# A linear-attention block with a block-quantised FFN on one core: new load order at the start, a new instruction order on five engines, and a last chunk that accumulates onto x1 in PSUM

## The chip, the core and the metric

The kernel runs on one core of a Trainium2 chip (trn2). The metric is the device time of one execution in microseconds, the median of several runs. The profiled execution is one run more, with every instruction recorded.

The engines are named as in the profile. PE is TensorE's matrix multiply and PEld its weight load, DVE is VectorE, ACT is ScalarE, POOL is GpSimd. SP is SyncE, which here only issues DMAs. A q behind a name stands for the sequencer of that engine.

## The reference

The input x is [2, 2048, 256] in f32. There are two sub-blocks, each with a residual and a LayerNorm behind it:

```python
# attention: linear, 16 heads of 16
qkv = x @ Wqkv.T + bqkv
q, k = elu(q * scale) + 1, elu(k * scale) + 1
k_cumsum, kv_cumsum = cumsum(k), cumsum(k * v)           # over the tokens
y = q * kv_cumsum / clip(sum_over_head(q * k_cumsum), 1e-3)
x1 = layernorm(x + y @ Wproj.T + bproj)
# FFN: both operands of both products block-quantised
h = gelu(bq(x1) @ bq(w_fc).T + b_fc)                     # 256 -> 1024
out = layernorm(x1 + bq(h) @ bq(w_pr).T + b_pr)          # 1024 -> 256
```

`bq` takes blocks of 32 along the contracted dimension, finds the largest magnitude of each, and rounds the block to 3 mantissa bits below that magnitude's power of two. Wqkv is [768, 256], w_fc [1024, 256], w_pr [256, 1024].

## The kernel before

The tokens are cut into 8 chunks of 512 tokens (4 tiles of 128), and the two batch rows alternate: chunk n is row n % 2, because the running sums of a row go from chunk to chunk. Chunk n's FFN runs interleaved with the attention of chunk n + 1.

Nothing is scheduled at run time. Each of the five engines has one list of operations, written out by hand call by call with the semaphore waits between, so an operation that waits holds up all that follow on its engine. The calls that the text names:

- SP (L242 to L373) issues the weight loads, then `load(n)` (x of a chunk, 512 KB), `turn_xq(n)` (one DMA transposition of the quantised x1 of a chunk), `turn_hq(n, t)` (one of a quantised h tile) and `store(n)` (512 KB). All are on one queue. ScalarE's queue carries the small bias loads and Wproj.
- TensorE (L2084 on). `project(n, a, c, ps)` makes one of the q, k, v halves, 4 matmul instructions in f32 (L2118). `denominators(n)` sums over heads; `project_out(n, g)` adds the output projection and its bias onto x, which ScalarE's `x_to_bank(n, g)` has copied to a PSUM bank (L771). `up(n, t, half)` makes half a tile of h: a bias matmul, then two (L2167, L2169). `down_bias(n, t)` and `down(n, t)` make the second FFN product of a tile, 1 and 8 matmuls, in the PSUM bank `dbank` (L2174, L2179). `transpose_xq_half` and `transpose_hq` turn xq and hq on TensorE for the last chunk.
- VectorE. `feature`, `multiply_kv`, the scans `sum_k` and `sum_kv`, `attention_out` (y, L1290). `stats_1`, `aggregate_1`, `mean_var_1` are the first LayerNorm's statistics, `stats_2` and so on the second's. For each h tile: `h_max` (largest magnitude of each block, L1231), `h_power`, `copy_h_power` (the power into PSUM, L1350), and `quantise_h` (L1244). `x_max`, `x_power`, `copy_x_power`, `quantise_x` are the same of x1. `residual_2(n, t)` adds x1 to the finished product of a tile (L1353). `w_max(0)` to `quantise_w(1)` quantise the weights at the start.
- GpSimd. `q_times_ksum`, `q_times_kvsum`, the small `rstd` and `shift` operations of the LayerNorms, `h_factor` and `x_factor`, and `round_h(n, t)` (h times the factor, rounded by the write to f16, L421) and `round_x`.
- ScalarE. The copies out of PSUM, relu and exp of the features, `gelu` (L763), `norm_1`, `norm_2`.

The chain of a quantised h tile crosses three engines, for instance (VectorE, GpSimd, GpSimd, VectorE):

```python
block_max(h_amax[:, t], h[:, t] ...)                       # h_max, then h_power
grid_factor(h_inv[:, t], h_pow[:, t], s_hinv)              # h_factor, L403
tensor_tensor(h_round[:, t % 2], h[:, t], h_inv[:, t], mult)   # round_h, L421
times_power(hq[:, t], h_round[:, t % 2], h_pow_ps[:, t])   # quantise_h, L1244
```

The last chunk's order differs: it has no next chunk to hide behind. Its first LayerNorm and x quantisation go by pairs of tiles (`PAIR[0]`, `PAIR[1]`), its second LayerNorm too, and its output is stored tile by tile. TensorE's list there is, for each tile t, `transpose_hq(7, t)`, `down_bias(7, t)`, `down(7, t)`; VectorE adds x1 with `residual_2(7, t)` and takes `stats_2` from that.

The bias rows that `project_out`, `up` and `down_bias` multiply by ones are made at the start: VectorE splits each f32 bias into three bf16 parts (L1221 to L1228), and nine small DMAs of SP bring them into rows.

## Time and profile before

| | us |
|---|---|
| median of 3 runs | 260.1 (259.67 to 260.75) |
| the profiled execution's own time | 259.58 |
| its span from first to last instruction | 257.5 |
| PE busy | 232.9 (90%) |
| DVE busy | 221.8 (86%) |
| ACT busy | 159.1 (62%) |
| POOL busy | 154.2 (60%) |

The span is what the trace covers, and the 2.1 us between it and the execution's own time lie outside. The page of the profile cuts the span into 40 slices and gives for each the busy share of each engine and the granted clock of TensorE; its groups of instructions give the mean of one; further views give the busy time of any stretch, the instructions in order of time with what they waited for, and the DMAs with the time from issue to landing.

### The profile page before, as it was taken

To read this page: it belongs to the slowest core of one execution; us is meant where nothing else is said; L and a number is where in the kernel's file an instruction comes from. 1 tells how busy PE (TensorE), PEld (TensorE's weight loads), DVE (VectorE), ACT (ScalarE), POOL (GpSimd) and SP (SyncE) were. 2 spreads that over 40 slices of the span, in tenths; PEclk is the share of its full clock that TensorE was granted. 3 is DMA by queue.
4 is the path that set the end of the run, shared out by engine and by line. 5 is a ranking of instruction groups with operands and counts; after the bars stand their busy time and mean duration, and the time that the engine had idled before them with its cause. 6 is when DMAs were issued, how large, how long until landed. Compare 5 with 4: busy or idle time off the path is not lost.

```text
span 257.5 us, 3489 instructions
## 1 busy us (share of the span) xinstructions
PE 232.9 (90%) x1192; PEld 143.3 (56%) x1204; DVE 221.8 (86%) x497; ACT 159.1 (62%) x262; POOL 154.2 (60%) x159
## 2 busy tenths in 40 slices
PE   7989899999989997999899997999899989876870
PEld 7536645665567555465576556565476535553350
DVE  1399799799998999699999998779899899988872
ACT  2662466875657762786669762797366935753833
POOL 1057357585558853398549664476547865985952
PEclk9999999999999999999999998899999999999997
DMA  5950200025502732035602743027801334253022
GB/s 148 357 150 3 76 7 1 3 41 141 102 4 44 192 91 43 0 62 148 159 0 41 163 130 37 0 42 179 149 0 37 64 73 114 41 96 110 0 81 81
DMA packets 49472, 20.68 MB, mean 80 GB/s; under 512 B 38960, under 2 KB 49200, under 8 KB 49456
## 3 DMA queue, kind: packets, MB, share of 16 engines
q1 hardware_dynamic: 47824, 20.20, 33.2%
q10 hardware_dynamic: 1632, 0.27, 0.6%
q8 instruction: 9, 0.15, 0.2%
q14 instruction: 7, 0.06, 0.1%
HBM read 7.35 MB, written 4.19 MB: 45 GB/s over the span
## 4 chain that ended last, share of the span: by engine, by line
PE 44%; DVE 27%; DMA 13%; ACT 6%; POOL 5%; issue 3%; SPq 0%; ACTq 0%; POOLq 0%; DVEq 0%
PE abank L2118 10%; PE hbank L2169 9%; DMA xqT<-xq 9%; PE bbank L2140 9%; DVE vbank L1231 5%; PE bbank L2125 4%; DVE ksum L1275 4%; PE hbank L2167 3%; DVE vbank L1295 3%; DVE hq L1244 3%; PE bbank L2131 3%; DMA Wqkv_sb<-in_L_attn_Wqkv_dram 2%; PE dbank L2179 2%; POOL x_round L415 2%; DVE qf L1268 2%
## 5 line engine op out<-in xcount | busy, mean ns | idle before, releaser
L2118 PE MATMUL abank<-xT,WqkvT 128*128 128x512 f32 x176 | 82.2, 596 | 0.1
L421 POOL TENSOR_TENSOR h_round<-h,h_inv 128x1024 f16<-128x1024 f32 x32 | 60.9, 1904 | 2.0
L763 ACT ACTIVATE h<-hbank 128x512 f32<-128x512 f32 x64 | 37.6, 599 | 26.6 <-PE hbank L2169 26.1
L1231 DVE TENSOR_REDUCE vbank<-h 128x32 f32<-128x1024 f32 (+1 forms) x34 | 43.5, 1281 | 5.7 <-ACT h L763 5.6
L2118 PEld LDWEIGHTS abank<-xT,WqkvT 128*128 128x128 f32 x176 | 31.4, 190 | 27.7 <-issue 22.9
L2169 PE MATMUL hbank<-w_fcT,xqT 128*128 128x512 bf16 x128 | 38.9, 386 | 6.7 <-DMA xqT<-xq 5.7
L756 ACT ACTIVATE expz<-abank,zbias_neg 128x512 f32<-128x512 f32 x30 | 20.6, 687 | 29.0 <-PE abank L2118 28.9
L2179 PE MATMUL dbank<-w_prT,hT 128*128 128x256 bf16 x256 | 33.2, 273 | 1.7 <-ACT hT L795 1.4
L2179 PEld LDWEIGHTS dbank<-w_prT,hT 128*128 128x128 bf16 x256 | 24.5, 98 | 13.2 <-issue 7.3
L2140 PE MATMUL bbank<-WprojT,y 128*128 128x256 f32 x128 | 31.7, 380 | 0.0
L383 POOL TENSOR_TENSOR qk<-qf,ksum 128x512 f32<-128x512 f32 x16 | 20.3, 1274 | 15.5 <-DVE ksum L1275 9.4
L386 POOL TENSOR_TENSOR num<-qf,kvsum 128x512 f32<-128x512 f32 x16 | 21.1, 1329 | 10.7 <-DVE kvsum L1280 10.4
L2140 PEld LDWEIGHTS bbank<-WprojT,y 128*128 128x128 f32 x128 | 21.8, 190 | 5.3 <-issue 0.6
L1244 DVE TENSOR_TENSOR hq<-h_round,vbank 128x1024 bf16<-128x1024 f16 x32 | 21.7, 680 | 2.1 <-POOL h_round L421 1.9
L403 POOL TENSOR_SCALAR h_inv<-h_pow 128x32 uint16<-128x32 uint16 x32 | 7.0, 218 | 22.9 <-DVE h_pow L1235 21.1
L759 ACT ACTIVATE expz<-expz 128x512 f32<-128x512 f32 x32 | 20.2, 630 | 0.8
L2167 PE MATMUL hbank<-bias_rows,ones_k 128*128 128x512 bf16 x52 | 20.2, 388 | 0.4 <-ACT xqT L790 0.3
L1275 DVE TENSOR_TENSOR_SCAN ksum<-vbank,ksum,kf 128x512 f32<-128x512 f32 x16 | 20.4, 1276 | 0.1
L1280 DVE TENSOR_TENSOR_SCAN kvsum<-vbank,kvsum,kv 128x512 f32<-128x512 f32 x16 | 19.7, 1241 | 0.0
L2169 PEld LDWEIGHTS hbank<-w_fcT,xqT 128*128 128x128 bf16 x128 | 12.7, 99 | 12.1 <-issue 1.8
L775 ACT ACTIVATE x<-bbank,shift,rstd 128x256 f32<-128x256 f32 x32 | 15.6, 563 | 6.0 <-POOL shift L394 5.9
L428 POOL TENSOR_TENSOR h_round<-h,w_inv 128x2048 f16<-128x2048 f32 x2 | 7.3, 3627 | 18.0 <-DVE w_inv L1239 18.0
(107 smaller groups left out, 378.6 us busy)
## 6 DMA issues: line engine op xcount, KB each, us to landing
x_sb<-in_L_attn_x_dram SPq DMA_DIRECT2D x8, 512.0 KB, 4.0
out_dram<-o_sb SPq DMA_DIRECT2D x7, 512.0 KB, 3.1
h<-in_L_ffn_w_fc_dram SPq DMA_DIRECT2D x1, 1024.0 KB, 9.7
h<-in_L_ffn_w_proj_dram SPq DMA_DIRECT2D x1, 1024.0 KB, 11.1
Wqkv_sb<-in_L_attn_Wqkv_dram SPq DMA_DIRECT2D x3, 256.0 KB, 6.3
out_dram<-o_sb SPq DMA_DIRECT2D x4, 128.0 KB, 1.7
hT<-hq SPq DMA_TRANSPOSE x28, 3.1
Wproj_sb<-in_L_attn_Wproj_dram ACTq DMA_DIRECT2D x1, 256.0 KB, 7.2
```

The lines of the kernel that those rows point to most:

```text
L386: nc.gpsimd.tensor_tensor(num[:, c], qf[:, c], kvsum[:, n % 2, c], ALU.mult).then_inc(s_num, 1)
L421: nc.gpsimd.tensor_tensor(h_round[:, t % 2].rearrange("p (g j) -> p g j", j=BLOCK_K), h[:, t].rearrange("p (g j) -> p g j", j=BLOCK_K), h_ ...
L756: nc.scalar.activation(expz[:, a, c], ps[:, :], ACT.Relu, bias=zbias_neg[:, row:row + 1], scale=-1.0).then_inc(s_relu[a], 1)
L763: nc.scalar.activation(h[:, t, half * HALF:(half + 1) * HALF], hbank[half][:, :], ACT.Gelu).then_inc(s_h, 1)
L1231: nc.vector.tensor_reduce(dst, src, AX_X, ALU.max, apply_absolute_value=True).then_inc(done, 1)
L1244: return nc.vector.tensor_tensor(dst.rearrange("p (g j o) -> p g j o", j=pairs, o=2), src.rearrange("p (g j o) -> p g j o", j=pairs, o=2), ...
L1275: nc.vector.tensor_tensor_scan(ksum[:, b, c], one.broadcast_to([P, TOK]), kf[:, c], ksum[:, b, c, TOK - 1:TOK], ALU.mult, ALU.add).then_in ...
L2118: last = nc.tensor.matmul(ps[:, :], WqkvT[:, k, e * P:(e + 1) * P], xT[:, k], start=(k == 0), stop=(k == CC - 1))
L2140: last = nc.tensor.matmul(dst, y[:, c, t * P:(t + 1) * P], WprojT[:, c], start=False, stop=(c == CC - 1), skip_group_check=True)
L2167: nc.tensor.matmul(hbank[half][:, :], ones_k[:, :], bias_rows[:, cols], start=True, stop=False)
L2169: last = nc.tensor.matmul(hbank[half][:, :], xqT[:, t, c], w_fcT[:, c, cols], start=False, stop=(c == CC - 1))
L2179: last = nc.tensor.matmul(down_ps, hT[:, slot, c], w_prT[:, c], start=False, stop=(c == HC - 1))
```

## The change

Four parts.

1. At the start SP asks for w_fc as the third load, ahead of Wqkv's q and v parts. ScalarE's queue loads bqkv as six rows of 128 (in place of 768 single elements), which TensorE transposes and VectorE copies, and Wproj ahead of the bias columns. VectorE runs `w_max(0)` ahead of the split of the biases. TensorE makes both k projections before it turns the q and v weights.
2. Last chunk: ScalarE copies x1 to the two banks `bbank` that the projection used. `down_onto_x1(t)`, the bias matmul and the eight others, accumulates onto it, and `residual_2(7, t)` goes; statistics and `norm_2_tile` read the banks.
3. The last tile of the last chunk is rounded by VectorE in place of GpSimd; its factor is copied to PSUM first.
4. The lists of all five engines are in a new order throughout, with the waits that the new order needs.

The diff, cut to its core. First two PSUM regions and SP's list:

```diff
+        h_inv_ps = vbank[:, 200:200 + 1 * HB].rearrange("p (k g) -> p k g", g=HB)
+        r2_last = [bbank[1 - t // 2][:, (t % 2) * C:(t % 2 + 1) * C] for t in range(TILES)]
...
             sp.dma_start(Wqkv_sb[:, 2:4], Wqkv_d[:, 2:4]).then_inc(s_wk, 16)
+            sp.dma_start(w_fc_sb, w_fc.rearrange("(e p) c -> p e c", p=P)).then_inc(s_wfc, 16)
             sp.dma_start(Wqkv_sb[:, 0:2], Wqkv_d[:, 0:2]).then_inc(s_wq_in, 16)
             sp.dma_start(Wqkv_sb[:, 4:6], Wqkv_d[:, 4:6]).then_inc(s_wv, 16)
-            sp.dma_start(w_fc_sb, w_fc.rearrange("(e p) c -> p e c", p=P)).then_inc(s_wfc, 16)
...
+            sp.wait_ge(s_seed, 4)
+            load(3)
             sp.wait_ge(s_hq, 1)
             turn_hq(0, 0)
             sp.wait_ge(s_hq, 2)
             turn_hq(0, 1)
-            load(3)
...
+            sp.wait_ge(s_seed, 8)
+            load(5)
             sp.wait_ge(s_hq, 9)
             turn_hq(2, 0)
...
             sp.wait_ge(s_hq, 15)
             turn_hq(3, 2)
+            sp.wait_ge(s_o, 3)
+            store(2)
             sp.wait_ge(s_hq, 16)
             turn_hq(3, 3)
-            store(2)
             sp.wait_ge(s_xq, 5)
             turn_xq(4)
             sp.wait_ge(s_hq, 17)
             turn_hq(4, 0)
-            sp.wait_ge(s_o, 4)
-            store(3)
             sp.wait_ge(s_hq, 18)
             turn_hq(4, 1)
             sp.wait_ge(s_hq, 19)
             turn_hq(4, 2)
             load(7)
+            store(3)
             sp.wait_ge(s_hq, 20)
             turn_hq(4, 3)
             sp.wait_ge(s_xq, 6)
```

GpSimd, in the last chunk:

```diff
             rstd_1(PAIR[1])
+            pool.wait_ge(s_xexp, 8)
+            x_factor(PAIR[0])
             pool.wait_ge(s_rs1, 9)
             shift_1(PAIR[1])
-            pool.wait_ge(s_xexp, 8)
-            x_factor(PAIR[0])
             pool.wait_ge(s_xinv, 8)
             round_x(7, PAIR[0])
...
             round_h(7, 2)
+            shift_2(ALL)
             pool.wait_ge(s_hexp, 32)
             h_factor(7, 3)
-            pool.wait_ge(s_hinv, 32)
-            round_h(7, 3)
```

ScalarE, its loads and its part of the last chunk:

```diff
-                act.dma_start(bqkv_sb[:, :], bqkv.rearrange("(e p) -> p e", p=P)).then_inc(s_bqkv, 16)
+            act.dma_start(bqkv_rows[:, :], bqkv.rearrange("(e p) -> e p", p=P)).then_inc(s_bqkv, 16)
+            act.dma_start(Wproj_sb[:, :, :], Wproj.rearrange("(e p) c -> p e c", p=P)).then_inc(s_wproj, 16)
...
+            def x1_to_bank(g):
+                nc.scalar.copy(bbank[1 - g][:, :], x1[:, (CHUNKS - 1) % 2, 2 * g:2 * g + 2].rearrange("p t c -> p (t c)")).then_inc(s_x1_bank, 1)
...
             norm_1(7, PAIR[1])
+            x1_to_bank(0)
             act.wait_ge(s_xqT_ps, 2)
             copy_xqT_half(7, 0, abank[1])
             act.wait_ge(s_h_ps, 57)
             gelu(7, 0, 0)
             act.wait_ge(s_h_ps, 58)
             gelu(7, 0, 1)
+            x1_to_bank(1)
```

VectorE, the new functions, the start and the last chunk:

```diff
+            def copy_h_factor(t, k):
+                nc.vector.tensor_copy(h_inv_ps[:, k], h_inv[:, t]).then_inc(s_hinv_bank, 1)
+
+            def round_h_vector(t, k):
+                nc.vector.tensor_tensor(h_round[:, t % 2].rearrange("p (g j) -> p g j", j=BLOCK_K),
+                                        h[:, t].rearrange("p (g j) -> p g j", j=BLOCK_K),
+                                        h_inv_ps[:, k].unsqueeze(2).broadcast_to([P, HB, BLOCK_K]), ALU.mult).then_inc(s_hround_v, 1)
...
+            dve.wait_ge(s_bq_ps, 1)
+            bias_terms()
+            dve.wait_ge(s_wfc, 16)
+            w_max(0)
+            dve.wait_ge(s_bias, 48)
+            split_biases()
+            dve.wait_ge(s_w_amax, 1)
+            w_power(0)
             dve.wait_ge(s_z[1], 1)
             feature(0, 1, 0, abank[1])
-            dve.wait_ge(s_wfc, 16)
-            w_max(0)
...
             quantise_h(6, 2)
             dve.wait_ge(s_st1, 8)
             aggregate_1(PAIR[0])
-            dve.wait_ge(s_proj, 16)
-            stats_1(PAIR[1])
-            dve.wait_ge(s_mv1, 8)
-            mean_var_1(PAIR[0])
+            copy_h_power(6, 3)
             dve.wait_ge(s_o, 6)
             dve.wait_ge(s_down, 25)
             residual_2(6, 0)
...
             quantise_h(6, 3)
+            dve.wait_ge(s_proj, 16)
+            stats_1(PAIR[1])
+            dve.wait_ge(s_down, 26)
+            residual_2(6, 1)
...
+            dve.wait_ge(s_xpow, 8)
+            dve.wait_ge(s_xround, 8)
+            quantise_x(PAIR[0])
             dve.wait_ge(s_x1, 9)
             x_max(7, PAIR[1])
...
+            dve.wait_ge(s_hinv, 32)
+            copy_h_factor(3, 0)
+            copy_h_power(7, 3)
+            dve.wait_ge(s_hinv_bank, 1)
+            round_h_vector(3, 0)
+            dve.wait_ge(s_hround_v, 1)
+            quantise_h(7, 3)
             dve.wait_ge(s_down, 30)
-            residual_2(7, 1)
+            stats_2_last(PAIR[0])
```

TensorE, the new functions, one place of the start and the end of its list:

```diff
+            def transpose_biases():
+                nc.tensor.transpose(dbank[:, 0:E], bqkv_rows[:, :], ident[0:E, 0:E]).then_inc(s_bq_ps, 1)
...
+            def down_onto_x1(t):
+                slot = (4 * (CHUNKS - 1) + t) % HT
+                nc.tensor.matmul(r2_last[t], ones_k[:, :], bias_rows[:, HID + C:], start=False, stop=False, skip_group_check=True)
+                for c in range(HC):
+                    last = nc.tensor.matmul(r2_last[t], hT[:, slot, c], w_prT[:, c], start=False, stop=(c == HC - 1), skip_group_check=True)
+                last.then_inc(s_down, 1)
...
+            transpose_rec(0, 1)
+            transpose_w_fc(1)
             pe.wait_ge(s_brow, 144)
             pe.wait_ge(s_seed, 1)
             pe.wait_ge(s_y, 2)
             project_out(0, 0)
...
             pe.wait_ge(s_hq, 31)
-            transpose_hq(7, 2, abank[0])
-            pe.wait_ge(s_r2, 30)
-            down_bias(7, 2)
+            transpose_hq(7, 2, abank[1])
             pe.wait_ge(s_hT[0], 176)
-            down(7, 2)
             pe.wait_ge(s_hq, 32)
-            transpose_hq(7, 3, abank[0])
-            pe.wait_ge(s_r2, 31)
-            down_bias(7, 3)
+            transpose_hq(7, 3, abank[1])
+            down_onto_x1(2)
             pe.wait_ge(s_hT[1], 176)
-            down(7, 3)
+            down_onto_x1(3)
```

## Rows read from the trace of the kernel before

**Rows 1.** Busy time by stretch: PE, PEld, DVE, ACT, POOL, then granted clock, DMA, GB/s.

```profile
152.00:180.00 28.00, 26.68 (x126) 16.31 (x126) 23.19 (x55) 18.50 (x30) 16.23 (x18) 0.94 0.39 83
208.00:230.00 22.00, 18.65 (x104) 11.81 (x103) 21.73 (x53) 11.93 (x20) 16.08 (x16) 1.00 0.39 80
```

**Rows 2.** TensorE in order of time, two of its waits: start, us, what, wait before.

```profile
102.91 0.59 PE L2169 MATMUL hbank<-w_fcT,xqT 128*128 128x512 bf16 x2 [1.76 <-DMA xqT<-xq]
158.49 0.59 PE L2169 MATMUL hbank<-w_fcT,xqT 128*128 128x512 bf16 x2 [1.32 <-DMA xqT<-xq]
```

**Rows 3.** Busy time, the 4 us behind the second of these waits.

```profile
159.00:163.00 4.00, 4.00 (x15) 2.08 (x14) 2.09 (x3) 2.62 (x4) 1.49 (x2) 0.57 0.00 0
```

**Rows 4.** SP's queue in order of time around `turn_xq(4)` and `turn_xq(5)`.

```profile
151.48 0.58 SPq L270 DMA_DIRECT2D out_dram<-o_sb  x1
153.09 1.29 SPq L262 DMA_TRANSPOSE xqT<-xq  x1
...
178.12 0.58 SPq L259 DMA_DIRECT2D x_sb<-in_L_attn_x_dram  x1
...
182.48 2.31 SPq L262 DMA_TRANSPOSE xqT<-xq  x1
```

**Rows 5.** The tile xqT, the one transposition issued at 153.09: time to landing.

```profile
DMA to landing us min/median/max: 5.1/5.1/5.1
```

**Rows 6.** DMA issues on the page: count, KB each, median us to landing.

```profile
out_dram<-o_sb SPq DMA_DIRECT2D x7, 512.0 KB, 3.1
h<-in_L_ffn_w_fc_dram SPq DMA_DIRECT2D x1, 1024.0 KB, 9.7
...
Wqkv_sb<-in_L_attn_Wqkv_dram SPq DMA_DIRECT2D x3, 256.0 KB, 6.3
...
bias_rows<-b_part SPq DMA_DIRECT2D x6, 0.5 KB, 6.7
xqT<-xq SPq DMA_TRANSPOSE x6, 3.5
```

**Rows 7.** The start in order of time.

```profile
2.83 1.11 SPq L248 DMA_DIRECT2D h<-in_L_ffn_w_fc_dram  x1
...
9.41 0.17 DVE L1223 CAST b_part<-b_rest 128x12 bf16<-128x12 f32 x1
...
12.83 2.28 DVE L1231 TENSOR_REDUCE vbank<-h 128x64 f32<-128x2048 f32 x1
...
14.71 0.60 SPq L256 DMA_DIRECT2D bias_rows<-b_part  x1
...
24.35 0.55 DVE L1287 RECIPROCAL rec<-den 128x64 f32<-128x64 f32 x1
...
28.30 0.27 PE L2138 MATMUL bbank<-bias_rows,ones_k 128*128 128x256 bf16 x1 [1.10 <-ACT bbank L771]
```

**Rows 8.** The chain that ended last, the transposes of half of w_fc.

```profile
25.87 0.45 PE hbank L2185 x8
```

**Rows 9.** The end in order of time.

```profile
228.05 0.74 DVE L1295 BATCH_NORM_STATS2 vbank<-bbank 128x6 f32<-128x256 f32 x2
...
232.59 0.68 DVE L1231 TENSOR_REDUCE vbank<-x 128x16 f32<-128x512 f32 x1
...
248.14 1.05 PE L2179 MATMUL dbank<-w_prT,hT 128*128 128x256 bf16 x8 [0.38 <-ACT hT L795]
...
251.46 0.42 DVE L1353 TENSOR_TENSOR r<-dbank,x 128x256 f32<-128x256 f32 x1 [0.58 <-PE dbank L2179]
```

**Rows 10.** Groups of instructions by shape: count, busy us, mean ns, idle before.

```profile
L421 POOL TENSOR_TENSOR h_round<-h,h_inv 128x1024 f16<-128x1024 f32 x32 | 60.9, 1904 | 2.0
...
L1231 DVE TENSOR_REDUCE vbank<-h 128x32 f32<-128x1024 f32 x32 | 39.0, 1218 | 5.7 <-ACT h L763 5.6
...
L1290 DVE TENSOR_TENSOR y<-num,bbank 128x512 f32<-128x512 f32 x16 | 10.6, 680 | 3.0 <-PE bbank L2131 2.9
...
L771 ACT COPY bbank<-x_sb 128x512 f32<-128x512 f32 x16 | 9.5, 592 | 3.5 <-DVE y L1290 3.3
```

More of the change, by code:

```diff
@@ L305, in _ @@
             turn_hq(2, 1)
-            sp.wait_ge(s_o, 2)
-            store(1)
             sp.wait_ge(s_hq, 11)
             turn_hq(2, 2)
-            load(5)
+            store(1)
             sp.wait_ge(s_hq, 12)
@@ L355, in _ @@
             turn_hq(6, 1)
+            sp.wait_ge(s_o, 6)
+            store(5)
             sp.wait_ge(s_hq, 27)
@@ L1301, in stats_2, with stats_2_last @@
                 last.then_inc(s_st2, 1)
+            def stats_2_last(ts):
+                for t in range(ts.start, ts.stop):
+                    last = nc.vector.bn_stats(stats2[:, t], r2_last[t])
+                last.then_inc(s_st2, 1)
             def aggregate(mv, stats, ts, done):
@@ L1491, in _ @@
             x_power(ALL)
+            dve.wait_ge(s_hround, 4)
+            quantise_h(0, 3)
+            dve.wait_ge(s_down, 2)
+            residual_2(0, 1)
+            dve.wait_ge(s_z[1], 6)
+            feature(2, 1, 1, abank[1])
             dve.wait_ge(s_xexp, 2)
             copy_x_power(ALL)
-            dve.wait_ge(s_down, 2)
-            residual_2(0, 1)
-            dve.wait_ge(s_hround, 4)
-            quantise_h(0, 3)
-            dve.wait_ge(s_z[1], 6)
-            feature(2, 1, 1, abank[1])
             dve.wait_ge(s_xpow, 2)
@@ L1863, in _ @@
             h_max(5, 0)
+            dve.wait_ge(s_hamax, 21)
+            h_power(5, 0)
+            dve.wait_ge(s_h, 44)
+            h_max(5, 1)
             dve.wait_ge(s_num, 13)
@@ L2075, in _ @@
             dve.wait_ge(s_down, 32)
-            residual_2(7, 3)
-            dve.wait_ge(s_r2, 32)
-            stats_2(PAIR[1])
+            stats_2_last(PAIR[1])
             dve.wait_ge(s_st2, 9)
@@ L2365, in _ @@
             transpose_x(4, 0, abank[0])
+            pe.wait_ge(s_hT[1], 48)
+            down(1, 3)
             pe.wait_ge(s_qk, 8)
             denominators(3)
-            pe.wait_ge(s_kv, 8)
-            transpose_x(4, 1, abank[1])
             pe.wait_ge(s_xqT, 48)
@@ L2373, in _ @@
             down_bias(2, 0)
+            transpose_x(4, 1, abank[1])
             up(2, 0, 1)
@@ L2504, in _ @@
             project_out(5, 1)
+            down_bias(4, 0)
             project(6, 0, 0, abank[1])
@@ L2538, in _ @@
             up(5, 1, 1)
+            pe.wait_ge(s_r2, 20)
+            down_bias(5, 0)
             pe.wait_ge(s_kv, 14)
```

833 lines of the change are left out of this document (405 added, 428 removed).

## The prediction, on record before the changed kernel ran

> **What bounds the kernel now.** I read the busy time by stretch first [rows 1]. From 152 to 180 us TensorE is busy 26.68 of 28 us and VectorE 23.19: TensorE's list of work sets the pace, and each order of that list with no hole in it takes the same time. From 208 to 230 us it is the other way round, VectorE 21.73 of 22 us, TensorE 18.65. So a reordering gains only where it closes a hole of TensorE before some 200 us, or shortens VectorE's list or the last chunk's chain after it. Next I listed TensorE's waits over 0.1 us between 30 and 208 us. There are five, all in one place: the first matmul of `up(n, 0, 0)` of a chunk waits for the DMA that turns `xq`. The two longest are those of chunks 2 and 4, 1.76 and 1.32 us [rows 2]. The second costs more than its wait: in the 4 us behind it TensorE's granted clock is 0.57 on the mean [rows 3], so it stood for most of that time at its lower level, 1.2 GHz, after a microsecond in which it did little. 4 x 0.43 = 1.7 us of full-speed work is lost there. Chunk 2's wait, though longer, was not followed by a low clock. SP's queue shows what went ahead of chunk 4's transfer: a store, issued 1.6 us before it [rows 4]. The transfer took 5.1 us to land [rows 5], where the median of the six is 3.5 [rows 6]. Last I read the start and the end in order of time [rows 7, 9].
>
> **The start: w_fc third, bqkv as rows, Wproj ahead of the bias columns.** Wqkv's parts, issued before w_fc, land 6.3 us after their issue, and w_fc 9.7 after its own, at 12.5 us [rows 6, 7]. So its 1 MB holds the queue for at least 3.4 us, and the two parts of Wqkv that now come behind it, 512 KB, held it up by at most half of that. Bounds of the gain: nothing, and 1.7 us. I take 1.4, as Wproj's 256 KB now move ahead too: w_fc at 11.1. The new order turns the q and v weights only behind both k projections, and these hide their later landing; were that cover gone, each microsecond would count in full. bqkv as rows costs one TensorE transpose and one VectorE copy while both wait for loads: nothing, else the few tenths that they take.
>
> What ends at `project_out(0, 0)` (28.30 us) is VectorE's list, which begins with a feature ahead of `w_max(0)` (12.83), near 12.1 us, and has no hole to the reciprocal at 24.35 [rows 7]. In the new order it begins with `w_max(0)` at 11.1, 1.0 us earlier. But the five operations of `split_biases`, 0.17 us each, which end in idle time at 9.6 now, stand inside it: with their waits some 1.0 us [rows 7]. Add 0.2 for copies and `w_scale` moved up: the list ends 0.2 later. On the other side `transpose_w_fc(1)`, 8 transposes or 0.45 us [rows 8], is put where TensorE waits 1.10 us for y [rows 7]. Start: +0.2 - 0.45, say -0.2 us, between -1.1 (the whole hole) and +1.4 (w_fc no earlier). The nine DMAs of the bias rows move with `split_biases`, by some 5 us: the last, issued at 14.71 now, lands 6.7 us later [rows 6, 7], then near 26.4. It is covered until 28.30; were it later than that, all would wait.
>
> **The middle: order and the DMA queue.** No instruction is added to chunks 1 to 6. `store(2)` is put ahead of `turn_hq(3, 3)`, a tile earlier, so it goes out several us ahead of `turn_xq(4)`, and a store lands in 3.1 us [rows 6]. Chunk 4's transfer then goes alone. The gain is between nothing (chunk 2's wait had no store beside it) and the whole wait, 1.32 [rows 2]. I take 0.6. With a smaller hole I expect the low clock to go, another 1.7 us, or else nothing. At chunk 5 the move is the wrong way: `load(7)`, issued at 178.12, 4.4 us ahead of `turn_xq(5)` [rows 4], gets `store(3)` right behind it, which now goes out before `turn_hq(4, 1)`. So 1 MB in place of 512 KB stands ahead of `turn_hq(4, 3)` and `turn_xq(5)`. Behind that transfer wait the eight `up` of chunk 5, then ScalarE's gelus and VectorE's `h_max`. Bounds: nothing, if the store is done by 182.48, and 3.1 us, a whole store. I take 0.6: the load has 4.4 us, and the store's end alone should reach into the transposition.
>
> The Trainium skill, "DMA: Bandwidth & Descriptors", section "Queues, rings and completion order", says that each DMA engine works off a ring in the order of issue. By it the transposition waits the whole store out, and the sum is 2.5 us higher; the trace agrees as far as it goes (a store 1.6 us ahead, 5.1 us to land).
>
> The other moves (`load(3)` and `load(5)` ahead of a `turn_hq`; `down_bias` and `transpose_x` among the `up`s) change places among work that TensorE does in any case. I cost them at nothing: what hides a late `hT` is the projection put ahead of `down`, and a wait longer than that would count in full. VectorE's order is new too; it has 28 - 23.19 = 4.81 us of holes at 152 to 180 us to take that [rows 1].
>
> **The end.** Four terms [rows 9, 10].
>
> First, the order ahead of the last `h_max`. `stats_1(PAIR[1])`, 0.74 us at 228.05, in time that VectorE would else wait for `h_round`, goes behind `quantise_h(6, 3)`; `residual_2(6, 0)` and others move up in its stead: +0.4. `shift_1(PAIR[1])` goes behind `x_factor(PAIR[0])`, which waits for VectorE's `x_power`. So the second pair's `norm_1` slips, and `x_max(7, PAIR[1])`, 0.68 us at 232.59, which fills the time until `x_round` is done, comes behind `quantise_x(PAIR[0])`: +0.7. Together +1.1, between nothing and 1.4.
>
> Second, the last tile's rounding: GpSimd's 1.90 us becomes a VectorE multiply of 1024 f32 elements. No row shows one; the nearest are 0.68 us for a multiply of 512 elements with one operand in PSUM, twice that 1.36, and 1.22 us for a reduction of the same tile. I take 1.30, and 0.2 for copying the factor, a small operation like that at 9.41: -1.90 + 1.30 + 0.2 = -0.4, between -0.5 and -0.3.
>
> The Trainium skill, "VectorE: DVE Perf Modes", section "The perf-mode tier table (the rule you actually need)", has a two-operand f32 instruction of 2048 elements at 2293 ns. Half of that is an estimate of 1.15 us from that page, by which this term would be -0.55.
>
> Third, `down(7, 2)` (1.05 us at 248.14) runs while tile 3 is rounded and turned. In the new order `transpose_hq(7, 3)` stands ahead of it, so it, with its bias matmul about 1.2 us, lies between the last transposition and the last `down`. The copy of `hT`, about 0.6, that stood there alone runs beside it: +0.5, between nothing and 1.2.
>
> Fourth, the last `residual_2` goes: 0.42 us at 251.46, -0.4; the other three lie off the chain, and I take the statistics from PSUM at the price of those from SBUF. The two copies of x1 on ScalarE, 0.59 us each, come while it waits for `xqT` and between gelus that VectorE is behind on: nothing, else 1.2.
>
> End: 1.1 - 0.4 + 0.5 - 0.4 = +0.8 us, between -0.9 and +3.1 (all four low, all four high with the copies).
>
> **Sum.** Start -0.2, chunk 4 -0.6 and -1.7, chunk 5 +0.6, end +0.8: -1.1 us. The profiled execution took 259.58 us, so 258.5; the median of the three runs shown, 260.1, is 0.5 above it, so **259.0 us**.
>
> **Rivals.**
>
> The clock's fall only moves. Of five waits one had it behind it, and not the longest; the new order shifts them all. Then 1.7 us comes back: 260.7.
>
> A better end. VectorE fills its holes otherwise than I placed them: the end is -0.5 in place of +0.8, and chunk 4's wait goes whole, 0.7 more: 259.0 - 1.3 - 0.7 = 257.0. For it are the holes that VectorE has to move work into [rows 1], against it that the order around `x_factor` is fixed.
>
> Slower: the store behind `load(7)`. If it holds `turn_xq(5)` up by its whole 3.1 us, that is 2.5 over my 0.6, and the clock falls behind so long a wait: 259.0 + 2.5 + 1.7 = 263.2. It decides from a delay of about 2 us on, together with the fall. Against it: 4.4 us lie between the load and the transposition.
>
> The change does not do what it says: w_fc lands no earlier, as Wproj now competes with it from the other queue. Then 1.4 us is missing at the start: 260.4.
>
> **Chances.** My forecast 0.38 (own range 257.8 to 260.2), the moved fall 0.22, the better end 0.20, the store 0.14, w_fc no earlier 0.06. About 0.5%, 1.3 us (258.8 and 261.4), is what a measurement can tell from no change here. Faster: all of the better end and 0.17 of the forecast, 0.37. Slower: the store and 0.05 of the moved fall, 0.19. Within: the rest, 0.44. For 8 in 10 the range ends inside the better end at 256.8, leaving 0.08 below, and at 262.0, leaving most of the store's case above.
>
> **What would show it.** Start: w_fc landing near 11 us and `project_out(0, 0)` at 28.3 +- 0.5. Chunk 4: its `xqT` lands in under 4.6 us, and no granted clock under 0.9 between 40 and 208 us. Chunk 5: its `turn_xq` lands 0.6 us later than now. End: the stretch from chunk 7's first x1 to the end of the span is 0.8 us longer, the VectorE rounding takes 1.2 to 1.4 us, the last `down` comes right behind the one before it. The prediction is wrong if the clock falls elsewhere, if the two DMAs ahead of `turn_xq(5)` cost over 2 us, or if VectorE's new order opens holes that reach TensorE before 200 us.

## The result, and the profile after

The changed kernel takes 256.73 us (median of four runs, 255.76 to 256.79) where the kernel before took 260.12 beside it: a ratio of 0.986, 95% interval [0.983, 0.989], so it is 1.4% faster, by more than the likeliest case said (259.0) and just under the low end of the range (256.8). Ratios below are to the kernel before on the same chip; they leave disturbed executions out. The profiled execution took 256.79 us with a span of 254.7 us, 2.79 less than before. Where the start of each chunk's first LayerNorm write (`norm_1`) stands tells where that came from:

| `norm_1` of chunk | 0 | 1 | 2 | 3 | 4 | 5 | 6 | 7 | end of span |
|---|---|---|---|---|---|---|---|---|---|
| before, us | 35.97 | 61.79 | 90.03 | 118.67 | 146.05 | 175.91 | 204.36 | 230.29 | 257.5 |
| after, us | 35.07 | 60.93 | 89.24 | 116.34 | 143.57 | 172.87 | 202.56 | 227.90 | 254.7 |
| earlier by | 0.90 | 0.86 | 0.79 | 2.33 | 2.48 | 3.04 | 1.80 | 2.39 | 2.8 |

So 0.9 came from the start, 1.5 at chunk 2 (behind its first x1), 0.6 at chunk 4; chunk 5 gave 1.2 back, chunks 6 and 7 brought 0.6, and the end 0.4. Of the 0.6, chunk 6's wait for `xqT` explains 0.3 (0.49 us before, 0.18 after); the rest was not followed.

The start in the changed kernel: VectorE in order of time, then TensorE's first output projection.

```profile
10.77 2.29 DVE L1238 TENSOR_REDUCE vbank<-h 128x64 f32<-128x2048 f32 x1 [2.18 <-DMA h<-in_L_ffn_w_fc_dram]
12.97 0.16 DVE L1230 CAST b_part<-b_cols 128x12 bf16<-128x12 f32 x1
...
13.79 0.17 DVE L1230 CAST b_part<-b_rest 128x12 bf16<-128x12 f32 x1
...
23.45 0.55 DVE L1294 RECIPROCAL rec<-den 128x64 f32<-128x64 f32 x1
...
27.40 0.27 PE L2162 MATMUL bbank<-bias_rows,ones_k 128*128 128x256 bf16 x1 [0.69 <-DVE y L1297]
```

`w_max(0)` starts as w_fc lands, at 10.8 us; the five operations of `split_biases` stand behind it; reciprocal and projection come 0.90 us earlier than in [rows 7].

The middle: TensorE's waits around chunks 4 and 5, then SP's queue there, then busy time by stretch (PE, PEld, DVE, ACT, POOL, granted clock, DMA, GB/s).

```profile
155.33 0.39 PE L2191 MATMUL hbank<-bias_rows,ones_k 128*128 128x512 bf16 x1 [0.64 <-DMA xqT<-xq]
182.59 1.05 PE L2203 MATMUL dbank<-w_prT,hT 128*128 128x256 bf16 x8 [1.06 <-DMA hT<-hq]
184.89 0.39 PE L2191 MATMUL hbank<-bias_rows,ones_k 128*128 128x512 bf16 x1 [1.25 <-DMA xqT<-xq]
```

```profile
150.62 1.23 SPq L269 DMA_TRANSPOSE xqT<-xq  x1
...
175.53 0.58 SPq L266 DMA_DIRECT2D x_sb<-in_L_attn_x_dram  x1
176.16 0.54 SPq L277 DMA_DIRECT2D out_dram<-o_sb  x1
177.16 2.00 SPq L274 DMA_TRANSPOSE hT<-hq  x1
179.43 1.92 SPq L269 DMA_TRANSPOSE xqT<-xq  x1
```

```profile
152.00:180.00 28.00, 27.36 (x132) 16.76 (x130) 24.19 (x57) 19.60 (x32) 17.23 (x18) 0.94 0.31 68
156.00:160.00 4.00, 4.00 (x16) 2.48 (x15) 1.66 (x6) 2.54 (x4) 1.26 (x1) 0.57 0.00 0
...
208.00:230.00 22.00, 19.67 (x117) 12.44 (x115) 21.00 (x55) 12.00 (x20) 16.60 (x18) 1.00 0.51 118
```

Against [rows 1 to 4]: chunk 2's wait is gone altogether, chunk 4's has shrunk from 1.32 to 0.64 us although no store stands near its transposition, and the low clock lies behind it as before, 0.57 over 4 us. At chunk 5 the store goes out 0.6 us behind the load, and TensorE waits twice, 1.06 and 1.25 us, where it waited 0.80 before.

The end, VectorE and then the last down projections:

```profile
231.65 0.42 DVE L1251 TENSOR_TENSOR xq<-x_round,vbank 128x512 bf16<-128x512 f16 x1 [1.13 <-POOL x_round L425]
231.99 0.69 DVE L1238 TENSOR_REDUCE vbank<-x 128x16 f32<-128x512 f32 x1
...
235.26 1.22 DVE L1238 TENSOR_REDUCE vbank<-h 128x32 f32<-128x1024 f32 x1
...
244.45 1.22 DVE L1368 TENSOR_TENSOR h_round<-h,vbank 128x1024 f16<-128x1024 f32 x1
245.71 0.69 DVE L1251 TENSOR_TENSOR hq<-h_round,vbank 128x1024 bf16<-128x1024 f16 x1
...
249.15 0.77 DVE L1312 BATCH_NORM_STATS2 vbank<-bbank 128x6 f32<-128x256 f32 x2 [1.51 <-PE bbank L2210]
```

```profile
246.54 0.61 PE L2186 MATMUL abank<-ident,hq 128*128 128x128 bf16 x8 [1.35 <-DVE hq L1251]
...
247.09 1.04 PE L2210 MATMUL bbank<-w_prT,hT 128*128 128x256 bf16 x8
...
248.08 1.04 PE L2210 MATMUL bbank<-w_prT,hT 128*128 128x256 bf16 x8
```

`x_max(7, PAIR[1])` has slipped behind `quantise_x(PAIR[0])`, with 1.13 us of idle ahead of that; VectorE's rounding takes 1.22 us; the last two down projections follow each other.

**What stood beside the late transpositions.** The prediction left chunk 2's wait without a cause, and the changed kernel removed it without a step that was meant to. The DMA queues by kind have the answer, and they had it in the kernel before: besides q1, SP's queue, there is q8, "instruction". It carries single packets of 16 KB (0.02 MB in the row), nine in the kernel, one per about 256 TensorE instructions (a matmul and its weight load are two). The experiments below move them by adding TensorE instructions: they are TensorE's program code. Here the kernel before in the tenth of a microsecond from 100.6, and in the stretch from 101.4 to 102.0 (queue, packets, MB, time of the packets that begin there as a share of 16 engines):

```profile
q8 instruction: 1, 0.02, 58.8%
...
q1 hardware_dynamic: 2, 0.00, 0.4%
```

58.8% of 16 engines for 0.1 us are 0.94 us of one DMA engine. Chunk 2's transposition was issued at 97.91; its data were through at 100.6, but for two last packets that came behind the code packet, and it landed at 102.6, a microsecond after those. The changed kernel at chunk 4, the packet from 153.1 and what follows from 153.9 to 154.7:

```profile
q8 instruction: 1, 0.02, 58.9%
...
q1 hardware_dynamic: 13, 0.00, 4.0%
```

Thirteen packets of the transposition are left behind the code packet, and it lands 4.7 us after its issue. At chunk 2 of the changed kernel the packet begins at 99.4, just as the transposition lands. The two landings, chunk 2 and chunk 4:

```profile
DMA to landing us min/median/max: 3.0/3.0/3.0
...
DMA to landing us min/median/max: 4.7/4.7/4.7
```

The lateness at chunk 5 has a code packet in it too. The store holds the two transpositions up, and that of xq still moves data when a packet begins at 182.73. The changed kernel from 182.7 to 182.8, and from 183.7 to 183.8, with nothing in between from 182.9 on:

```profile
q8 instruction: 1, 0.02, 64.9%
...
q1 hardware_dynamic: 2, 0.00, 2.9%
```

The rest of the data was through at 182.9. An estimate from these rows: landing some 0.5 us after its last packet, as at chunk 2, the transposition would have landed at 183.3, 3.9 us behind its issue and not 5.4, and TensorE, busy with `down` until 183.64, would not have had the wait of 1.25 us. The 1.06 us for `hT` lie ahead of the packet and are the store's. The other three kernels with `store(3)` behind `load(7)` show the same, and no run separates the two causes.

To meet a packet is not enough. At chunk 3 of the changed kernel one begins at 125.32, 2.5 us behind the issue, just as at chunk 4, yet nothing of the transposition is left behind it, and it lands in 3.0 us. A packet holds one DMA engine, so I take it that it matters whether that engine still has something of the transposition to move; which engine a packet goes over the trace does not show. The fifteen profiled kernels have 90 transpositions of xq. 18 of them took over 4 us from issue to landing (4.5 to 5.6), and each of these had packets left behind a code packet. The 55 with no code packet between issue and landing took 3.0 to 3.8.

The Trainium skill, "Runtime: NRT & Kernel Launch", section "Instruction fetch mechanics", says that code is refilled in blocks of 16 KiB, 256 instructions, and that crossing a block is "mostly hidden". The size and the count agree with the rows. For TensorE's own issue the traces of both kernels agree as well, as each of its waits of over 0.15 us ends with another engine or with a DMA of the kernel; a transposition on the same DMA engine does pay. The Trainium skill, "DMA: Bandwidth & Descriptors", section "Queues, rings and completion order", says that a DMA engine takes turns between its queues a whole packet at a time, and with that the trace agrees: 0.94 us in one piece.

### The profile page after: what moved, and what is told of

Read it like the earlier page. It is cut to its first block, busy times and chain, and to the rows that moved or that the text cites. A ratio compares the mean times of both kernels' runs of the same rounds, so it can differ in the third digit from the quotient of the medians.

```text
span 254.7 us, 3501 instructions
## 1 busy us (share of the span) xinstructions
PE 233.9 (92%) x1205; PEld 143.4 (56%) x1205; DVE 221.0 (87%) x496; ACT 159.8 (63%) x264; POOL 152.0 (60%) x158
## 4 chain that ended last, share of the span: by engine, by line
DVE 33%; PE 30%; POOL 17%; DMA 10%; ACT 4%; issue 3%; ACTq 0%; DVEq 0%; POOLq 0%
POOL h_round L431 11%; PE abank L2142 8%; DVE vbank L1238 7%; DMA xqT<-xq 6%; PE bbank L2149 5%; DVE hq L1251 4%; PE hbank L2193 4%; DVE vbank L1302 3%; DVE ksum L1282 3%; PE hbank L2191 2%; DVE y L1297 2%; DMA x_sb<-in_L_attn_x_dram 2%; POOL x_round L425 2%; DVE kf L1275 2%; PE dbank L2203 2%
## 5 line engine op out<-in xcount | busy, mean ns | idle before, releaser
L431 POOL TENSOR_TENSOR h_round<-h,h_inv 128x1024 f16<-128x1024 f32 x31 | 58.9, 1902 | 1.9
L2203 PE MATMUL dbank<-w_prT,hT 128*128 128x256 bf16 x224 | 29.1, 273 | 1.5 <-DMA hT<-hq 1.4
L2203 PEld LDWEIGHTS dbank<-w_prT,hT 128*128 128x128 bf16 x224 | 21.5, 98 | 13.2 <-issue 8.0
L2191 PE MATMUL hbank<-bias_rows,ones_k 128*128 128x512 bf16 x64 | 24.7, 386 | 3.3 <-DMA xqT<-xq 2.2
L407 POOL TENSOR_TENSOR rstd<-vareps,minus_half 128x4 f32<-128x4 f32 (+1 forms) x9 | 8.4, 937 | 12.8 <-DVE vareps L1332 12.7
```

Source lines behind the costliest of these rows:

```text
L431: nc.gpsimd.tensor_tensor(h_round[:, t % 2].rearrange("p (g j) -> p g j", j=BLOCK_K), h[:, t].rearrange("p (g j) -> p g j", j=BLOCK_K), h_ ...
L2191: nc.tensor.matmul(hbank[half][:, :], ones_k[:, :], bias_rows[:, cols], start=True, stop=False)
L2203: last = nc.tensor.matmul(down_ps, hT[:, slot, c], w_prT[:, c], start=False, stop=(c == HC - 1))
```

## The experiments

**Moving the code packets a little.** Fewer warm-up transposes at the start shift each packet against the work. The kernel before with `before_code_later`, the changed kernel with the other two:

```diff
-    WARM_UP = 20
+    WARM_UP = 14
```

and, in `after_code_earlier` only, behind the warm-up:

```diff
+            for _ in range(12):
+                nc.tensor.transpose(dbank[:, 0:6], ident[0:6, :], ident[0:6, 0:6])
```

> The kernel before with 14 in place of 20 warm-up transposes: 12 TensorE instructions fewer, so each of the 16 KB packets of instruction code on queue q8 (one per about 256 TensorE instructions) falls some 0.5 to 1.2 us later against the work; SP's list is unchanged. Theory 1, the code packet: in the kernel before, the packet at 100.62 us (0.94 us long) stood in the tail of chunk 2's transposition of xq (landing 4.7 us) and the one at 156.12 in that of chunk 4 (5.1 us); moved behind them, chunk 2 lands in 3.0 to 3.3 us and chunk 4 in 3.9 to 4.3, the waits fall from 1.76 and 1.32 us to under 0.6 each, and the time is 1.0 to 2.5 us under the kernel before: about 258.3. Theory 2, the order of stores and loads made those landings late: landings of 4.7 and 5.1 us stay, and the time is 260.1 +- 0.5.

> The changed kernel with 14 in place of 20 warm-up transposes; SP's list is unchanged. Theory 1, the code packet: the packet at 153.14 us, which stood in the tail of chunk 4's transposition (4.7 us), falls behind it; chunk 4 lands in 3.0 to 3.3 us, its wait goes from 0.64 us to under 0.3, chunk 5 stays late because of the store (5 us or more); the time is 0.3 to 0.7 us under the changed kernel, near 256.2, and 1.7 us lower still if the low clock behind chunk 4 goes with the wait. Theory 2, the order of stores and loads: landings and time stay as in the changed kernel, 256.7 +- 0.4.

> The changed kernel with 14 warm-up transposes and 12 tiny ones (6 columns) behind them: 12 TensorE instructions more than the changed kernel has, 24 more than the one before this. Theory 1, the code packet: the packets at 99.41, 125.33 and 153.14 us fall 0.4 to 0.8 us earlier and so into the packets of the transpositions of chunks 2, 3 and 4; at least two of the three land in 4.0 to 4.7 us (3.0, 3.0 and 4.7 in the changed kernel), and the time is 0.5 to 2 us above the changed kernel: about 257.8. Theory 2: landings and time stay, 256.7 +- 0.4.

Ratios 1.000 [0.997, 1.004], 0.987 [0.983, 0.990] and 0.984 [0.979, 0.990]: no change against the kernel each was made from. In `before_code_later` the packets still begin 2.7 and 3.0 us behind the issue at chunks 2 and 4, which land in 4.7 and 5.1 us; in `after_code_earlier` chunk 4 lands in 4.7, with the packet 2.7 us behind the issue. Only `after_code_later` came out as expected at chunk 4: packet at 153.34, 2.8 us behind the issue, landing 3.3 us. Its time did not fall with that: in the profiled execution the low clock came at 182.2 and at 230.0 us instead of 156.1. In `after_code_earlier`, where two of three were to be late, chunks 2 and 3 landed in 3.2 and 3.1. So the expectation failed: in these traces most packets that meet a transposition begin 2.5 to 3.5 us behind its issue, as its data end, and a dozen instructions don't take them out of that stretch. What is left of the transposition behind the packet is decided by tenths of a microsecond and, it seems, by the DMA engine that the packet goes over.

**Moving them far.** `before_code_far` adds 76 TensorE instructions:

```diff
-    WARM_UP = 20
+    WARM_UP = 13
+            def tiny(n):
+                for _ in range(n):
+                    nc.tensor.transpose(dbank[:, 0:6], ident[0:6, :], ident[0:6, 0:6])
+            tiny(21)
...
+            tiny(10)
             pe.wait_ge(s_wprojT, 1)
...
+            pe.wait_ge(s_kv, 2)
+            tiny(14)
             pe.wait_ge(s_brow, 144)
```

> The kernel before, with 13 warm-up transposes in place of 20 and 45 tiny transposes (6 columns each) in three places where TensorE waits in the first 28 us: 76 TensorE instructions more, so that each 16 KB packet of code is asked for 76 instructions, some 6 to 8 us, earlier in the work. The shift of 12 instructions tried before was smaller than the transposition itself: the packet still began at the end of chunk 2's and of chunk 4's transposition. Theory 1, the code packet is what made them late: now neither has a packet behind it, chunk 2's transposition lands in 3.0 to 3.4 us (4.7 before) and chunk 4's in 3.8 to 4.4 (5.1), the wait of 1.76 us goes to about 0.3 and that of 1.32 to under 0.8; the time is 1 to 2.2 us under the kernel before. Theory 2, the order of SP's list made them late: 4.7 and 5.1 us stay, time within 0.6 us.

Ratio 0.988 [0.985, 0.991]. Landings of chunks 1 and 2:

```profile
DMA to landing us min/median/max: 4.7/4.7/4.7
...
DMA to landing us min/median/max: 3.1/3.1/3.1
```

Chunk 2 lands in 3.1 us and chunk 4 in 3.7, neither with a wait, and no low clock follows. The packet from 73.82 now hits chunk 1, issued at 71.20, which takes 4.7 us and makes TensorE wait 2.2. With SP's list untouched the late landing went where the packet went: theory 1 holds. The kernel gains about as much as by the whole change, and this although its first `norm_1` came 2.8 us later than before, at 38.77 (for the changed start see the last section).

**The store alone.** `before_store2` moves one line of the kernel before.

```diff
+            sp.wait_ge(s_o, 3)
+            store(2)
             sp.wait_ge(s_hq, 16)
             turn_hq(3, 3)
-            store(2)
```

> The kernel before with one line moved: store(2) ahead of turn_hq(3, 3), as the changed kernel has it. The prediction's theory, the store 1.6 us ahead of turn_xq(4) made it late: it lands in under 4.6 us, 0.6 us of wait go, and the time is 0.6 to 1.3 us under the kernel before. Rival, the code packet behind the transposition: it still lands in 4.5 us or more, as in the changed kernel (4.7), chunk 2 is untouched (4.7), and the time gains at most 0.4 us.

Ratio 0.997 [0.996, 0.999]. Chunk 4's wait and landing:

```profile
159.57 0.59 PE L2170 MATMUL hbank<-w_fcT,xqT 128*128 128x512 bf16 x2 [1.00 <-DMA xqT<-xq]
...
DMA to landing us min/median/max: 4.8/4.8/4.8
```

The rival's landing; the gain, 0.7 us, is more than it allowed and within the prediction's. The landing fell by 0.3 us, from 5.1, and the wait by 0.32, from 1.32: that much was the store's share.

**store(3) put back.** In the changed kernel:

```diff
+            sp.wait_ge(s_o, 4)
+            store(3)
             sp.wait_ge(s_hq, 18)
             turn_hq(4, 1)
...
             load(7)
-            store(3)
```

> The changed kernel with one line moved: store(3) ahead of turn_hq(4, 1), where the kernel before had it, in place of behind load(7). If the store behind load(7) is what delays chunk 5: hT of tile (4, 3) no longer waits 1.06 us, turn_xq(5) lands in 3.5 to 4.2 us in place of 5.4, its wait falls from 1.25 us to under 0.8, and the time is 1.0 to 1.5 us under the changed kernel: about 255.4. Rival, VectorE sets the pace from 200 us on, so that a gain at chunk 5 is lost before chunk 7: the landings are better, but the time is within 0.4 us of the changed kernel's 256.7. Rival, the store waits for its data and holds turn_hq(4, 1) and turn_hq(4, 2) up: TensorE waits for hT near 172 us, and the time is no better.

Ratio 0.975 [0.970, 0.980], 254.29 us: with this one line the changed kernel is about 1% faster still, and it is the fastest version measured. `turn_xq(5)` lands in 3.8 us and its wait is gone, but it is also clear of the code packet, which now begins at 177.68, 0.35 us ahead of its issue. From chunk 5's `norm_1` to chunk 6's 28.25 us pass in place of 29.69. From chunk 4's to chunk 5's it is 27.74 in place of 29.30: in this execution no low clock followed chunk 4, though TensorE waited 0.63 us there.

**The start.** `after_wfc_fifth` puts w_fc behind Wqkv's parts and Wproj behind the bias columns again. `store3_split_first` starts from the kernel with `store(3)` put back, runs `split_biases` first, and has Wproj behind the bias columns as well. The two edits, without ScalarE's line for Wproj:

```diff
-            sp.dma_start(w_fc_sb, w_fc.rearrange("(e p) c -> p e c", p=P)).then_inc(s_wfc, 16)
             sp.dma_start(Wqkv_sb[:, 0:2], Wqkv_d[:, 0:2]).then_inc(s_wq_in, 16)
             sp.dma_start(Wqkv_sb[:, 4:6], Wqkv_d[:, 4:6]).then_inc(s_wv, 16)
+            sp.dma_start(w_fc_sb, w_fc.rearrange("(e p) c -> p e c", p=P)).then_inc(s_wfc, 16)
```

```diff
+            dve.wait_ge(s_bias, 48)
+            split_biases()
             dve.wait_ge(s_wfc, 16)
             w_max(0)
-            dve.wait_ge(s_bias, 48)
-            split_biases()
```

> The changed kernel with the loads as in the kernel before: w_fc behind the q and v parts of Wqkv, Wproj behind the bias columns; all else as changed. If the early w_fc is what gained at the start: w_fc lands near 12.4 us in place of 10.8, VectorE's list and the first norm_1 come 1.3 to 1.6 us later (near 36.5 us), and the time is 1.0 to 1.6 us over the changed kernel's: about 258. Rival, the list has holes that take the delay (q and v land earlier by then): under 0.5 us.

> The kernel with store(3) put back, and the five operations of split_biases ahead of w_max(0), with the three bias columns asked for ahead of Wproj as in the kernel before. The prediction costed these five at 1.0 us on VectorE's list; in the trace they take 0.90 us between w_max and w_power. If they are on the path: VectorE does them in its idle time before w_fc lands (10.8 us), the first norm_1 comes 0.7 to 0.9 us earlier than 35.07 us, and the time is 0.6 to 0.9 us under 254.3. Rival, w_fc or the parts of Wqkv land later without Wproj ahead, or TensorE's list takes over as the bound before project_out(0, 0): gain under 0.3 us.

Ratios 0.991 [0.989, 0.994] and 0.978 [0.975, 0.980]. With w_fc fifth, VectorE's list begins 1.48 us later and its reciprocal comes as much later:

```profile
12.25 2.29 DVE L1238 TENSOR_REDUCE vbank<-h 128x64 f32<-128x2048 f32 x1 [2.94 <-DMA h<-in_L_ffn_w_fc_dram]
...
24.93 0.55 DVE L1294 RECIPROCAL rec<-den 128x64 f32<-128x64 f32 x1
```

So the early loads, w_fc and Wproj together, are worth 1.48 us at that place. (The first `norm_1` came 3.1 us later in this execution, as a low clock stood from 24.7 to 28.1.) Splitting the biases first did not gain: VectorE did them from 9.71 to 10.7, and `w_max(0)` began at 10.77 as before, but TensorE then waited 0.98 us for the second chunk of x at 19.70, and the reciprocal came at 24.47. Another load took the place of the five operations; why it was late was not tried.

**The end, term by term.** `store3_code_far` is the kernel with `store(3)` put back and 108 TensorE instructions more (13 warm-ups, and 61 tiny transposes in four places of the start). `far_down2_first`, `far_x_max_first` and `far_pool_rounds` start from it.

> The changed kernel with store(3) put back, and 13 warm-up transposes in place of 20 with 61 tiny ones (6 columns) in four places where TensorE waits in the first 36 us: 108 TensorE instructions more, so that no 16 KB packet of code is asked for while a transposition of xq is on its way. Theory 1, the code packet: all six transpositions of xq land in 3.0 to 3.8 us (with store(3) put back alone, chunk 4's took 4.7), the wait of 0.6 us at chunk 4 goes, and the time is 0.5 to 1.2 us under that kernel's 254.3: about 253.4, provided the tiny transposes delay no start. Rival, the tiny transposes lie on the path at the start: the first norm_1 comes over 0.4 us later than 35.4, and the time is no better.

Ratio 0.977 [0.973, 0.981]. All six transpositions landed in 3.0 to 3.1 us, and no clock under full speed is recorded from 4.6 to 250.3 us; the shortest executions took 253.4 and 253.5. The median of its six executions, 256.7, did not gain: they ran from 253.4 to 259.9 us, and only one of the short ones was traced. A cost moved along with the packets, too. One begins at 113.32 and meets `turn_hq(2, 0)`, issued at 109.57 behind `load(5)`, which lands in 6.3 us where the changed kernel has 4.3, and TensorE waits:

```profile
115.93 1.05 PE L2210 MATMUL dbank<-w_prT,hT 128*128 128x256 bf16 x8 [1.10 <-DMA hT<-hq]
```

The first output projection came at 27.95, 0.24 us later than with `store(3)` put back alone.

`far_down2_first`, and `store3_down2_first` with the full warm-up:

```diff
             pe.wait_ge(s_hT[0], 176)
+            down_onto_x1(2)
             pe.wait_ge(s_hq, 32)
             transpose_hq(7, 3, abank[1])
-            down_onto_x1(2)
```

> The kernel of this call named store3_code_far, with the down projection of tile (7, 2) ahead of the transposition of tile (7, 3), as the order was in the kernel before. The prediction's third term of the end put 0.5 us on the new order. If it is right: from the start of quantise_h(7, 3) to the start of the last down projection 2.37 us become about 2.0, and the time is 0.3 to 0.5 us lower than that kernel's. Rival: down(7, 2) then holds the transposition up, and nothing is gained (within 0.15 us).

> The changed kernel with store(3) put back and all its 20 warm-up transposes, and with the down projection of tile (7, 2) ahead of the transposition of tile (7, 3), as in the kernel before: the try of far_down2_first without the low clock that fell into its tail. If the prediction's third end term is right (0.5 us for the new order): from the start of quantise_h(7, 3) to the start of the last down projection 2.26 to 2.37 us become 1.8 to 2.0, and the median is 0.3 to 0.5 us under 254.3. Rival: the transposition of (7, 3) then waits for down(7, 2), which waits for its hT, and the stretch stays within 0.15 us.

Ratios 0.981 [0.977, 0.986] and 0.983 [0.980, 0.986]: no gain; the second is slower than the same kernel without the move (0.975). In both a low clock fell into the tail, from 240 us. TensorE in the second:

```profile
243.73 0.61 PE L2187 MATMUL abank<-ident,hq 128*128 128x128 bf16 x8
...
245.07 0.28 PE L2209 MATMUL bbank<-bias_rows,ones_k 128*128 128x256 bf16 x1 [0.73 <-ACT hT L800]
...
246.07 0.61 PE L2187 MATMUL abank<-ident,hq 128*128 128x128 bf16 x8
...
247.41 0.28 PE L2209 MATMUL bbank<-bias_rows,ones_k 128*128 128x256 bf16 x1 [0.73 <-ACT hT L800]
```

From a transposition to the matmul behind its copy 1.34 us pass, both times. Set on the undisturbed tail of `after_store3`, whose transposition of tile 2 starts at 241.73, that gives, as an estimate, a last down projection at 241.73 + 2.34 + 1.34 + 0.11 = 245.5, against 245.23 there. By it the new order saves 0.3 us; it doesn't cost.

`far_x_max_first` puts `shift_1(PAIR[1])` and `x_max(7, PAIR[1])` back ahead, `far_pool_rounds` gives the last tile's rounding back to GpSimd:

```diff
+            dve.wait_ge(s_x1, 9)
+            x_max(7, PAIR[1])
+            dve.wait_ge(s_xamax, 9)
+            x_power(PAIR[1])
...
             quantise_x(PAIR[0])
```

```diff
+            pool.wait_ge(s_hinv, 32)
+            round_h(7, 3)
...
-            round_h_vector(3, 0)
             quantise_h(7, 3)
```

> The kernel of this call named store3_code_far, with shift_1(PAIR[1]) ahead of x_factor(PAIR[0]) on GpSimd and x_max(7, PAIR[1]) ahead of quantise_x(PAIR[0]) on VectorE, as in the kernel before. The prediction put 0.7 us of its first end term on this. If it is right: the first h_max of chunk 7 comes 0.6 to 0.8 us earlier after norm_1 than in the changed kernel (7.36 us), and the time is 0.5 to 0.8 us lower. Rival, seen in the trace of the changed kernel: the slip costs 0.77 us, but aggregate_2 that moved into the wait gives 0.46 back there; then the stretch shrinks to 6.6 to 6.9 us all the same, or, if GpSimd's second rounding of x is what ends last, by under 0.3 us.

> The kernel of this call named store3_code_far, with the last tile rounded by GpSimd as in the kernel before, the copy of its factor and VectorE's rounding left out. The prediction's second end term put 0.4 us on VectorE's rounding; the trace of the changed kernel has 1.22 + 0.19 us where GpSimd took 1.90. If so: from h_max(7, 3) to quantise_h(7, 3) 0.4 to 0.6 us more, and the time is 0.4 to 0.6 us higher than that kernel's. Rival: the last tile waits for something else (the transposition, the down projection before it): under 0.2 us.

For `far_x_max_first`, whose executions ran from 253.1 to 260.6 us, no ratio could be formed, and a low clock stood from 232.1 to 235.5, so only the stretch up to its first microsecond is read, in which VectorE waits for ScalarE alone: from the first `norm_1` of chunk 7 to `quantise_x(PAIR[1])` 6.77 us pass (226.45 to 233.22), in `store3_code_far` 6.90. The old order is worth 0.13 us there, not 0.7: VectorE then waits for the second pair's x1, which comes 2.3 us behind the first pair's. `far_pool_rounds`: ratio 0.981 [0.977, 0.985], too wide to tell; in its trace

```profile
244.77 1.22 DVE L1241 TENSOR_REDUCE vbank<-h 128x32 f32<-128x1024 f32 x1
...
248.80 0.69 DVE L1254 TENSOR_TENSOR hq<-h_round,vbank 128x1024 bf16<-128x1024 f16 x1 [1.72 <-POOL h_round L432]
```

4.03 us pass from the last `h_max` to `quantise_h(7, 3)`, in the changed kernel 3.60: GpSimd's rounding costs 0.43 us more, as predicted.

## Why the prediction was wrong, by its own steps

| term | predicted | measured |
|---|---|---|
| start | -0.2 | -0.9 |
| chunk 2's wait | not in the sum | -1.5 |
| chunk 4's wait | -0.6 | -0.6 |
| low clock behind it | -1.7 | 0 |
| chunk 5 | +0.6 | +1.2 |
| chunks 6 and 7 | 0 | -0.6 |
| end | +0.8 | -0.4 |
| sum | -1.1 | -2.8 |

The misses cancel in part: 4.0 us of gain were not foreseen (chunk 2, the start, the end, chunks 6 and 7), and 2.3 us that were counted did not come or were lost (the clock, chunk 5).

- **Chunk 2.** The step that failed most is "what went ahead of chunk 4's transfer: a store". The store was named as the cause of one late landing, and the longer wait of the two was left with none, with the remark that it had no store beside it. That remark was the evidence against the cause. A code packet explains both, and moving the packets far, with SP's list untouched, moved the waits. That chunk 2's wait went in the changed kernel is luck: nothing in the change aims at it, and the packet begins at 99.41 as the transposition lands at 99.42. More than half of the 2.8 us comes from there.
- **Chunk 4.** The wait fell by 0.68 us, about as much as taken, but only in part for the reason given. With the store far away the transposition still took 4.7 us (under 4.6 was promised), and the store's move alone was worth 0.32 us of the wait (`before_store2`); which of the other moves gave the rest was not tried.
- **The clock.** "With a smaller hole I expect the low clock to go" missed in the profiled execution. It fell right behind chunk 4's wait in four of the profiled kernels (before, changed, `before_code_later`, `store3_down2_first`; waits of 0.6 to 1.3 us). It did not in `after_code_earlier`, `after_store3`, `store3_split_first`, `before_store2` and `after_wfc_fifth`, which waited 0.6 to 1.0 us there; in the last two it fell elsewhere. So the length of the wait does not decide, and what does stays open. A term read from one execution was entered as a gain of every execution. Of the four of the changed kernel, the one with a mean granted clock of 0.999 took 255.76 us, 1.0 less than the profiled one with 0.987.
- **Chunk 5.** The direction held, the term was mis-sized: 1.2 us lost, and 1.44 gained when the store was put back. `turn_hq(4, 3)`, issued 1.0 us behind the store, landed in 5.4 us where it had 3.8 before, and `turn_xq(5)` in 5.4: 1.06 and 1.25 us of waits. "The store's end alone should reach into the transposition" counted the transposition of xq and not the one of hq ahead of it, for which `down` waits. Of these the second is not the store's alone, as the code packet at 182.73 ends it; the prediction had no such term. The first is what the prediction took from the Trainium skill, "DMA: Bandwidth & Descriptors", section "Queues, rings and completion order", the order of issue: in the trace the data of `turn_hq(4, 3)` begin to move as the store's end, from 180.3 us on. It took 1.6 us longer to land than before and not 3.1, since part of the store was through by then.
- **The start.** w_fc landed at 10.8 (11.1 said) and VectorE's list, which in the kernel before began at 12.16, began 1.39 earlier instead of 1.0. The five operations cost 0.90, as said. But 0.2 for copies and `w_scale` was wrong, as `w_scale(0)` had stood in that list before too, and the list got 0.4 shorter, 0.22 of that a wait for `denominators` that went. The 0.45 for `transpose_w_fc(1)` was not on the path at all: the projection waits for y, 0.69 us still in the changed kernel.
- **The end.** Second and fourth terms held (-0.43 in `far_pool_rounds`, -0.56 between the two kernels, and -0.48 from the last down projection to its statistics, against -0.4 each). The first was +0.31, not +1.1: the 0.4 for the order ahead did not come (from `stats_1` of the first pair to its `norm_1` 3.60 us, 3.66 before), and of a slip of 0.77 up to `quantise_x(PAIR[1])` 0.46 came back behind it, because `aggregate_2` moved out of that stretch into a wait. The order around `x_factor`, to which the prediction put 0.7, was worth 0.13 (`far_x_max_first`). The rows point to `stats_1(PAIR[1])`, which moved behind `quantise_h(6, 3)`: counted from the first `norm_1` it starts 1.98 us later than before, and the second pair's `norm_1` starts 2.68 us behind the first pair's in place of 1.05. That was not tried by itself. The third was +0.3 from `quantise_h(7, 3)` to the last down projection (2.37 us, 2.09 before) in place of 0.5, and by the estimate above the old order would have cost 0.3 more there, with tile 3 ready earlier.
- **The better end**, a rival at 0.20 and 257.0, came nearest in time, by half of its mechanism. The end came at -0.4 where it said -0.5, but chunk 4's whole wait did not go; chunk 2's 1.5 us, which stood in no case of the prediction, brought the time there.

## What to carry to other kernels

Before a late DMA is put down to its own queue, list the packets of every queue in the microseconds around its end: the code of the busiest engine comes over the same DMA engines. Moving the packets moves the cost: they can meet the next transposition. A cause that explains one of two like waits and not the longer one is no cause yet. A long store belongs well ahead of the short transpositions that an engine waits for, and not behind a load that stands in front of them already.

## What the runs showed that was not expected

A code packet of 16 KB held one DMA engine for 0.9 to 1.5 us, and cost a transposition of which packets were left behind it some 1.5 us of landing time (3.0 to 3.3 us without, 4.7 to 4.9 with, no store near). In `store3_code_far`, where no transposition of xq met one, all six landed within 0.1 us of each other.

Replacing 7 of the 20 full warm-up transposes by tiny ones of 6 columns did not always keep TensorE's clock. Eight f32 projections of the first chunk, in `store3_code_far` and in `far_pool_rounds`, which have the same start (busy us, mean ns, idle before):

```profile
L2149 PE MATMUL abank<-xT,WqkvT 128*128 128x512 f32 x8 | 3.7, 605 | 0.0
```

```profile
L2149 PE MATMUL abank<-xT,WqkvT 128*128 128x512 f32 x8 | 6.7, 1019 | 0.0
```

In the second the first `norm_1` came at 41.35 us, 5.7 later than in the first: the matmuls run near the lower of the two levels, 1.2 GHz, and only they tell it, as the clock's record begins later there. In both `before_code_later` and `before_code_far`, with 14 and 13 full warm-ups, the start was late too, by 1.2 and 2.8 us; in `after_code_later`, `after_code_earlier` and `far_down2_first`, with 14, 14 and 13, it was not. What decides stays open. No profiled kernel with all 20 showed projections that long.
